# Result rows numbered by partition, two key tiles ahead of the turned maxima, and the first expert tile's up products around the last cross projection

## The edit

The rows of `results` are numbered so that the eight rows of a partition's tokens (two choices, four token tiles) lie one behind the other; `gathered` has its two middle axes swapped to match. The three score products of key tiles 1 and 0 of batch 1 are put ahead of and behind `max_rows_of(1)`, and their fourth products follow the copied maxima. The rows of expert tile 0 are turned inside the value products of the last token tile; the first half of its up products stands ahead of the last `cross_transposes`, the second half between it and the last `cross_projection`. ScalarE copies the turned rows of tile 0 ahead of the last `copy_outputs`. In the expert loop `turn_x2(1)` comes behind `down` of the same round.

```diff
+FIRST_ROWS_AT = 16
+KEYS_BEHIND = {n - XT: SCORE_RING[n % 3] - 2 for n in range(XT, XT + 3) if SCORE_RING[n % 3] > 2}
...
-        gathered = [sb(f"gathered{b}", [P, QT, 2, ZW]) for b in range(NB)]
+        gathered = [sb(f"gathered{b}", [P, 2, QT, ZW]) for b in range(NB)]
...
+        def picked_rows(b, k):
+
+            return results[b].rearrange("(p k t) w -> p k t w", k=2, t=QT)[:, k, :, :]
...
-                    sp.dma_start(gathered[b][:, :, k, :],
-                                 results[b][k * TB:(k + 1) * TB, :].rearrange("(t p) w -> p t w", p=P)).then_inc(taken_in[b], 16)
+                    sp.dma_start(gathered[b][:, k, :, :], picked_rows(b, k)).then_inc(taken_in[b], 16)
...
-            copy_outputs(NT - 1)
...
             copy_rows_T(0)
+            copy_outputs(NT - 1)
             copy_rows_T(1)
...
+            def key_scores(b, k):
+
+                m = XT * b + k
+                pe.wait_ge(S["x1T_low"], b + 1)
...
+                if b and k == 0:
+                    pe.wait_ge(S["xmax_taken"], NB * QT_CHUNKS)
+                if b and k in KEYS_BEHIND:
+                    pe.wait_ge(S["xnorm_done"], XOB * (QT - 1) + KEYS_BEHIND[k])
+                if m >= 3:
+                    pe.wait_ge(S["xexp_done"], m - 2)
...
+                nc.tensor.matmul(to, fold[:, b, 0, cols], x1T[:, 0, tok], start=True, stop=False)
+                nc.tensor.matmul(to, fold[:, b, 0, cols], x1T[:, 1, tok], start=False, stop=False)
+                nc.tensor.matmul(to, fold[:, b, 1, cols], x1T[:, 0, tok], start=False, stop=False)
+
+            def less_maxima(b, k):
+
+                if k == 0:
+                    pe.wait_ge(S["xrows_copied"], b + 1)
+                nc.tensor.matmul(bank[SCORE_RING[(XT * b + k) % 3]], indicator[:, k * P:(k + 1) * P], xneg_rows[:, b, :],
+                                 start=False, stop=True).then_inc(S["xst_ready"], 1)
...
+                    if b == 0 or k > 1:
+                        key_scores(b, k)
+                    elif k == 0:
+                        key_scores(1, 1)
+                        max_rows_of(1)
+                        key_scores(1, 0)
+                    less_maxima(b, k)
...
+                        if n == NT - 1 and k == FIRST_ROWS_AT:
+                            turn_rows_of(0)
-                if b == 0:
-                    max_rows_of(1)
...
-            def up(n):
+            def up(n, halves=(0, 1)):
...
-                for m in range(2):
+                for m in halves:
...
+            up(0, (0,))
             cross_transposes(NT - 1)
-            turn_rows_of(0)
+            turn_rows_of(1)
+            up(0, (1,))
             cross_projection(NT - 1)
-            turn_rows_of(1)
...
-                if n < TILES:
+                if 0 < n < TILES:
                     up(n)
                 side_work(n)
                 if n + 2 < TILES:
                     turn_rows_of(n + 2)
+                if n >= 2:
+                    down(n - 2)
                 if n == X2T_TILE:
                     turn_x2(1)
-                if n >= 2:
-                    down(n - 2)
...
-            (np.arange(2 * QT)[None] * P + np.arange(P)[:, None] + 1).astype(np.float32)], axis=1),
+            (np.arange(P)[:, None] * 2 * QT + np.arange(2 * QT)[None] + 1).astype(np.float32)], axis=1),
```

More of the change, by code:

```diff
@@ L787, in _ @@
             results_stored(act, 1)
-            act.dma_start(gathered[1][:, :, 1, :],
-                          results[1][TB:2 * TB, :].rearrange("(t p) w -> p t w", p=P)).then_inc(taken_in[1], 16)
+            act.dma_start(gathered[1][:, 1, :, :], picked_rows(1, 1)).then_inc(taken_in[1], 16)
             act.wait_ge(S["final_scales"], 1)
@@ L1325, in roots_of @@
                 v, y, tmp = (small[:, k, 0:n] for k in (2, 3, 4))
-                link(nc.vector.tensor_scalar(v, gathered[b][:, first:last, :, D + 1].rearrange("p t k -> p (t k)"),
+                link(nc.vector.tensor_scalar(v, gathered[b][:, :, first:last, D + 1].rearrange("p k t -> p (k t)"),
                                              4 * EXPERT_EPS, None, ALU.add))
@@ L1330, in roots_of @@
                     ins = nc.vector.tensor_tensor(row_d[:, 10 + k, b * QT + first:b * QT + last],
-                                                  y.rearrange("p (t k) -> p t k", k=2)[:, :, k],
+                                                  y[:, k * (last - first):(k + 1) * (last - first)],
                                                   row_d[:, 8 + k, b * QT + first:b * QT + last], ALU.mult)
@@ L1339, in combine @@
                         n = b * QT + t
-                        ins = nc.vector.scalar_tensor_tensor(out=x2[:, n, :], in0=gathered[b][:, t, k, 0:D],
+                        ins = nc.vector.scalar_tensor_tensor(out=x2[:, n, :], in0=gathered[b][:, k, t, 0:D],
                                                              scalar=row_d[:, 10 + k, n:n + 1], in1=x2[:, n, :],
@@ L1747, in bias_columns, with turn_rows_of @@
                 ins.then_inc(S["bias_ready"], 1)
+            def turn_rows_of(n):
+                b, t = divmod(n, GT)
+                rows_ready(pe, n)
+                if n:
+                    pe.wait_ge(S["xT_copied"], n)
+                else:
+                    pe.wait_ge(S["xexp_done"], NB * XT)
+                nc.tensor.transpose(bank[ROWS_T_BANK][:, P * (n % 2):P * (n % 2 + 1)], slot_rows[b][:, t, 0:D],
+                                    ident).then_inc(S["xT_ready"], 1)
             def prefix(b):
@@ L1762, in prefix @@
                 ins.then_inc(S["prefix_ready"], 1)
+            def key_scores(b, k):
+                m = XT * b + k
+                pe.wait_ge(S["x1T_low"], b + 1)
+                if b == 0 and k == 0:
+                    pe.wait_ge(S["exp_done"], UNITS * STEPS)
+                if b and k == 0:
[4 more added lines that the diff above has]
+                    pe.wait_ge(S["xexp_done"], m - 2)
+                to = bank[SCORE_RING[m % 3]]
+                cols = slice(k * P, (k + 1) * P)
+                tok = slice(b * TB, (b + 1) * TB)
+                nc.tensor.matmul(to, fold[:, b, 0, cols], x1T[:, 0, tok], start=True, stop=False)
+                nc.tensor.matmul(to, fold[:, b, 0, cols], x1T[:, 1, tok], start=False, stop=False)
+                nc.tensor.matmul(to, fold[:, b, 1, cols], x1T[:, 0, tok], start=False, stop=False)
@@ L1764, in _ @@
+            def less_maxima(b, k):
[3 more added lines that the diff above has]
+                                 start=False, stop=True).then_inc(S["xst_ready"], 1)
             for b in range(NB):
                 for k in range(XT):
[L1766 to L1770, removed]
-                        if b == 0:
-                            pe.wait_ge(S["exp_done"], UNITS * STEPS)
@@ L1774, in _ @@
[L1774 to L1782, removed]
@@ L1783, in _ @@
-                    nc.tensor.matmul(to, fold[:, b, 1, cols], x1T[:, 0, tok], start=False, stop=False)
-                    nc.tensor.matmul(to, indicator[:, cols], xneg_rows[:, b, :], start=False,
-                                     stop=True).then_inc(S["xst_ready"], 1)
+                    if b == 0 or k > 1:
[4 more added lines that the diff above has]
+                        key_scores(1, 0)
@@ L1850, in side_work @@
                         (turn_gates if step < 2 else beta_rows)(b, step % 2)
-            def turn_rows_of(n):
+            def up(n, halves=(0, 1)):
                 b, t = divmod(n, GT)
[L1855 to L1861, removed]
-            def up(n):
-                b, t = divmod(n, GT)
-                pe.wait_ge(S["xT_copied"], n + 1)
-                pe.wait_ge(w_loaded[n % W_RING], 16 * (n // W_RING + 1))
-                for m in range(2):
+                if 0 in halves:
+                    pe.wait_ge(S["xT_copied"], n + 1)
+                    pe.wait_ge(w_loaded[n % W_RING], 16 * (n // W_RING + 1))
+                for m in halves:
                     to = bank[UP_BANK[n % 2][m]]
```

## What the kernel has to compute

```python
x = layernorm(x + diff_attention(x))    # causal, 16 heads, softmax A minus lambda * softmax B
x = layernorm(x + cross_attention(x, ctx_768))  # 16 heads of 64, 154 keys
# experts: 8, each token takes its top 2
probs = softmax(xf @ Wr + br); topw, topi = top_k(probs, 2); topw /= topw.sum(-1)
y_e = norm(xf + (gelu(xf @ Wi_e + bi_e) * sigmoid(xf @ Wg_e + bg_e)) @ Wo_e + bo_e) * gamma_e + beta_e
x = layernorm(xf + sum_e c[t, e] * y_e)
```

## Baseline

| | before |
|---|---|
| time, median of 3 runs | 432.67 us (430.14 to 435.98) |
| the profiled execution's own time | 430.22 us |
| its span | 428.4 us |
| granted TensorE clock, mean | 0.976 |
| busy: PE, DVE, ACT, POOL | 386.6 us (90%), 290.1 us (68%), 224.7 us (52%), 123.4 us (29%) |
| chain that ended last, by engine | PE 71%, DVE 16%, ACT 6%, issue 3%, DMA 2% |

### Profiler output for the unedited kernel

How to read it: one execution, slowest core, us unless ns; L and a number is a source line. 1 busy time by engine, 2 the same in 40 slices (tenths; PEclk the granted TensorE clock), 3 DMA queues, 4 the chain that set the end, 5 groups by cost and what they waited for, 6 DMA issues and landing times.

```text
span 428.4 us, 9674 instructions
## 1 busy us (share of the span) xinstructions
PE 386.6 (90%) x3635; PEld 312.0 (73%) x3656; DVE 290.1 (68%) x754; ACT 224.7 (52%) x562; POOL 123.4 (29%) x190
## 2 busy tenths in 40 slices
PE   6797999999999989999999989999899999999910
PEld 3475666666666666866699977699889999999900
DVE  7589968888788887655475534362267975679636
ACT  3732766666666667735611125611279876777700
POOL 8200334535555534200000000042002674223420
PEclk9899999999999999999999999999999999999975
DMA  4874054250111100010000000087144678466120
GB/s 148 252 230 103 28 138 119 52 122 28 27 43 36 27 3 3 2 63 1 2 0 2 2 0 2 22 222 245 48 145 158 184 211 268 133 250 202 48 58 24
DMA packets 37822, 39.07 MB, mean 91 GB/s; under 512 B 6162, under 2 KB 32895, under 8 KB 37776
## 3 DMA queue, kind: packets, MB, share of 16 engines
q1 hardware_dynamic: 35216, 35.64, 28.6%
q0 software_dynamic: 1472, 2.13, 1.5%
q10 hardware_dynamic: 1088, 0.67, 0.6%
HBM read 29.47 MB, written 9.75 MB: 92 GB/s over the span
## 4 chain that ended last, share of the span: by engine, by line
PE 71%; DVE 16%; ACT 6%; issue 3%; DMA 2%; POOL 0%; SPq 0%; POOLq 0%; DVEq 0%; ACTq 0%
PE bank L1564 9%; DVE neg_max L1075 8%; PE duo L1516 7%; PE bank L1812 6%; PE bank L1549 5%; PE duo L1812 4%; PE bank L1896 4%; PE duo L1877 4%; PE bank L1877 4%; PE duo L1720 3%; PE duo L1520 2%; PE duo L1666 2%; PE bank L1481 2%; PE duo L1618 2%; PE duo L1781 2%
## 5 line engine op out<-in xcount | busy, mean ns | idle before, releaser
L687 ACT ACTIVATE probs<-bank 128x512 f32<-128x512 f32 x160 | 87.7, 599 | 47.6 <-PE bank L1549 46.7
L1075 DVE TENSOR_REDUCE neg_max<-duo 128x2 f32<-128x1024 f32 (+2 forms) x96 | 96.6, 1036 | 12.7 <-PE duo L1520 12.6
L881 POOL TENSOR_SCALAR_AFFINE_SELECT probs<-probs 128x512 f32<-128x512 f32 x64 | 40.5, 637 | 97.5 <-ACT probs L687 97.5
L909 POOL DMA_INDIRECT results<-z,owner x30 | 30.1, 1003 | 50.6 <-DVE z L1304 46.1
L1564 PE MATMUL bank<-probs,v_now 128*32 128x128 f32 (+2 forms) x896 | 41.3, 322 | 0.0
L1171 DVE TENSOR_REDUCE xneg<-duo 128x3 f32<-128x462 f32 (+1 forms) x48 | 27.0, 582 | 14.7 <-PE duo L1668 14.4
L704 ACT COPY wkv<-bank 128x512 f32<-128x512 f32 x16 | 8.6, 589 | 47.4 <-PE bank L1712 47.4
L1564 PEld LDWEIGHTS bank<-probs,v_now 128*32 128x32 f32 x896 | 23.8, 109 | 12.2 <-issue 6.2
L924 POOL COPY x_second<-x_both 128x512 f32<-128x512 f32 x2 | 1.2, 612 | 108.3 <-DVE x_both L982 108.3
L1896 PE MATMUL bank<-wo_all,hidden 128*128 x240 | 31.9, 276 | 0.5 <-DVE hidden L1289 0.5
L1289 DVE SCALAR_TENSOR_TENSOR hidden<-gate,gelu 128x512 f32<-128x512 f32 x30 | 20.8, 693 | 17.1 <-ACT gate L770 9.1
(11 more groups left out here) (263 smaller groups left out, 799.1 us busy)
## 6 DMA issues: line engine op xcount, KB each, us to landing
w_ring<-in_Wig SPq DMA_DIRECT2D x30, 512.0 KB, 4.5
stacks<-scratch SPq DMA_DIRECT2D x16, 128.0 KB, 2.2
wo_all<-in_Wo_e SPq DMA_DIRECT2D x4, 512.0 KB, 5.7
slots<-x SPq DMA_DIRECT2D x2, 967.5 KB, 7.0
scratch<-early SPq DMA_DIRECT2D x6, 256.0 KB, 3.6
scratch<-x SPq DMA_DIRECT2D x4, 256.0 KB, 2.4
x_both<-scratch SPq DMA_DIRECT2D x32, 32.0 KB, 1.9
k_late<-scratch SPq DMA_DIRECT2D x32, 32.0 KB, 2.0
```

The lines of the kernel that those rows point to most:

```text
L687: nc.scalar.activation(to, source, ACT.Exp).then_inc(S["exp_done"], 1)
L881: nc.gpsimd.affine_select(out=blocks, in_=blocks, compare_op=ALU.is_ge, fill=0.0, base=0, pattern=[[0, QT], [1, P]], channel_multiplier=-1 ...
L909: nc.gpsimd.indirect_dma_start(results[b], bass.IndirectOffsetOnAxis(owner[:, b, t:t + 1], 0), z[:, n % Z_RING, :], None, bounds_check=2 * ...
L1075: nc.vector.tensor_reduce(neg_max[:, s % 2, heads[0]:heads[-1] + 1, qt], source, AX.X, ALU.max, negate=True).then_inc(S["slot_free"], 1)
```

## Forecast, written ahead of the run

The end was taken to be set by TensorE's list and the waits interrupting it. Terms of 1.4 + 1.5 + 0.7 = 3.6 us lead from 432.7 to 429.0 us, range 425.0 to 432.5 us.

## Timing with the edit

Run time went down by 1.2%.

The changed kernel takes 426.34 us (median of 6 runs, 425.55 to 427.32), the kernel before 431.59 us (median of 6 runs, 430.14 to 435.98). The ratio is 0.9882, with a 95% interval of 0.9849 to 0.9915: 5.1 us faster, between 3.7 and 6.5 us.

What follows compares the result with a forecast made beforehand.

Steps and rivals of the forecast that it cites:

- the two larger terms: Batch 1's scores, six products before the copy's end, 1.4 us; the experts' start, up products into idle time, net 1.5 us.
- second term: At the experts' start, tile 0's up products and the first down product fill TensorE's idle time: net 1.5 us.
- third: In the tail, pieces four times as long with bytes unchanged shorten the last load's 3.9 us to its reader: 0.7 us.
- Six score products ahead of the copied maxima: At batch 1's scores, six products of about 0.23 us run before ScalarE's copy ends: 1.4 us, all expected to stay.
- Tile 0's up products and the order of x2 and down: Experts' start: projection 0.6 us later, regained in the second norm; first down product fills the 0.83 us wait; net 1.5 us.
- Longer pieces in the last load: Tail, last load to first reader, 3.9 us: pieces four times as long, bytes unchanged, 0.7 us less.
- The way to the slower side: Projection's 0.6 us delays batch 1's x2, gates, scatter, or tile 0's late rows stop TensorE; other gains vanish: about 433.5 us.

## Review

### Why the prediction was right

The forecast was 429.0 us, 3.6 us faster than 432.67 us, in a range of 425.0 to 432.5 us, and most likely within 2%. Measured were 426.34 against 431.59 us, 5.1 us faster (3.7 to 6.5): inside the range, 2.7 us below the forecast. The places were right, and so was the mechanism of the two larger terms. That the forecast sum of 3.6 us comes near the 4.0 us of the stages is partly luck, since its second term was 0.8 us too small and its third 0.4 us too large.

The main cause is TensorE work put into waits that TensorE's own chain contained, in two places: around the copied maxima of batch 1 (1.45 us of stage time) and at the start of the experts (2.26 us net). With only the first place changed the kernel took 0.9941 of its time before, with only the second 0.995. The new numbering of the result rows adds 0.3 us. Together the stages are 4.0 us shorter (1.45 + 2.26 + 0.3), which the measured interval contains.

- **Six score products ahead of the copied maxima, forecast 1.4 us.** Right. From ScalarE's copy to the last exponential of batch 1 it took 23.42 us before and 21.97 us after, 1.45 us less, in every trace that has this part and in none that lacks it. The score loop behind is TensorE's (busy 21.93 of the 21.97 us), so nothing was lost. The forecast priced the moved products, six of 0.23 us, and not the room for them: of it the prediction had only the copy of 0.58 us. TensorE's waits there were 0.71 us in front of the maxima's transposes and 0.67 us behind them, together 1.38 us. That the room was as long as the work had not been worked out.

- **Tile 0's up products and the order of x2 and down, forecast 1.5 us net.** The mechanism was right, the size too small. The step that failed is the price: the last projection was to start 0.6 us later. Counted from the last exponential it started 0.15 us later (33.91 against 33.76 us) and was added to x 0.05 us later (35.90 against 35.85 us), since the half in front fits into VectorE's division and the other half into ScalarE's copies of the turned outputs. The gain was 2.31 us, from the add to the logits of batch 1 (10.19 to 7.88 us). TensorE's three waits from the last exponential to these logits, 0.69 us in front of the cross transposes, 0.62 in front of the projection and 0.83 in front of the turned x2, became one of 0.64 in front of the turned x2. The gain has two parts. VectorE's list has tile 0's product of Gelu and Tanh in the middle of the second norm, and it waited 1.33 us for the Tanh; with the up products made earlier that wait is gone, and with the old order of x2 and down kept the logits came 1.29 us earlier (10.19 to 8.90). The down product in the wait for x2 brings the other 1.02 us; put in alone, it brought 0.86 us and a ratio of 0.9968 (0.9948 to 0.9988).

- **Longer pieces in the last load, forecast 0.7 us.** Less than half of that. Issue to reader took 3.60 and 3.59 us in the two traces with the new numbering, and 3.77 to 3.99 us in the six with the old one: about 0.3 us. The step that failed is the 0.7 us itself: it rested on no row that shows what a piece costs. The pieces did become fewer: the profile counts 36,286 DMA packets against 37,822, with 39.07 MB in both. But four times as long with the same bytes they changed little. The Trainium skill ("DMA: Bandwidth & Descriptors", Specifications) puts the least size for full rate at 512 bytes. A row of 130 floats has 520 bytes, so an estimate by that figure is that the longer pieces bring nothing; the traces nearly agree, with 0.3 us of 3.9.

- **The way to the slower side: a later projection that delays x2 and the scatter of batch 1, or late rows of tile 0.** Neither came about. x2 came earlier, not later, and tile 0's rows were turned inside the value products without a wait. The rows of batch 1's first expert tile are near their limit, though. With only the score products of the key tiles moved TensorE waited 1.0 us for them, in the kernel after not at all; among the other traces the wait comes and goes too, between nothing and 0.6 us.

**What stays open.** The middle of the measured gain is 5.1 us, the stages give 4.0. The unchanged kernel, run again, gave a ratio of 0.9995 and the same stage lengths to 0.06 us, so the stage lengths don't hide the missing 1.1 us. The parts' own times show the same excess: the ratios with the numbering alone, the key tiles alone and the up products with the new order alone (0.9987, 0.9941, 0.995) multiply to 0.9878, close to the 0.9882 of the whole. Most of the excess is with the key tiles, about 2.5 us by the ratio for 1.45 us of stage; taken by the means of the same runs it is 2.1 us (429.72 against 431.79). The stretches that the change doesn't touch vary by about as much from execution to execution (252.65 to 253.86 us up to the copied maxima, 88.90 to 90.34 us from the logits to the last scatter), and the interval spans 2.8 us; whether the 1.1 us is more than that wasn't settled.

### What to carry to other kernels

Work moved into a wait of the engine that sets the pace is worth its own length if the wait is as long and that engine also sets the pace behind it; here 6 products of 0.23 us, put into waits of 1.38 us, brought 1.45 us. So read the length of the wait before pricing the work. Look also at what the moved work's result was blocking in another engine's list: over half of the larger gain (1.29 of 2.31 us) was VectorE's norm, which stood behind one product that waited for ScalarE. Compare two traces by stages that start and end at the same instructions: the spans differed by 2.8 us here, where the stages add up to 4.0 and the times say 5.1.

### What the hardware showed that was not expected

The first 30 us of equal instructions differ between executions by the granted clock. These are the windows from 20 to 30 us of before (first) and after (second): us, busy time of each engine, granted clock, DMA share, GB/s.

```profile
20.00:30.00 10.00, 9.57 (x55) 7.48 (x55) 7.31 (x14) 3.06 (x6) 0.00 (x0) 0.88 0.57 179
```

```profile
20.00:30.00 10.00, 9.70 (x50) 7.43 (x49) 5.96 (x9) 2.91 (x5) 0.00 (x0) 0.76 0.49 156
```

And the chain of waits at the same sixteen products, of before (first) and after (second):

```profile
19.41 5.21 PE bank L1481 x16
```

```profile
18.91 6.64 PE bank L1484 x16
```

The kernel after began them 0.5 us earlier and needed 1.4 us longer for them, at a granted clock of 0.76 in that window, a mixture of the two levels of 1.2 and 2.4 GHz. Just before, from 15 to 20 us, TensorE was busy only 2.23 of 5 us, but in before no more (2.16), so this doesn't tell the two apart. In all eight traces the granted clock of the window from 20 to 30 us lies between 0.76 and 0.89, and the two traces of the unchanged kernel have 0.88 and 0.84. The earlier start and the longer products together give the 0.9 us by which the copied maxima of after come later in the trace (253.86 against 252.95), though the change doesn't reach that part.

The load of batch 1's first expert rows, of 193.5 KB, landed 2.9 us after its issue in the first trace of before, 3.3 us in that of after and 4.5 us in that with only the key tiles' score products moved, with loads of weights around it. Why it differs isn't shown. Up to 1 us of a change's gain can so come and go at one wait.
